# Two batches out of step through an attention projection, a norm and a recurrence

**Trace summary.** One profiled execution on the slowest core, in us unless ns is written; L12 is line 12 of the kernel. 1 busy time (PEld: TensorE's weight loads), 2 busy tenths in 40 slices (PEclk: granted clock), 3 DMA queues, 4 the chain that ended last, 5 costly groups with the idle time before them and its releaser, 6 DMA issues. The chain is left out here.

```text
span 941.1 us, 11162 instructions
## 1 busy us (share of the span) xinstructions
PE 881.2 (94%) x3920; PEld 536.5 (57%) x3920; DVE 580.7 (62%) x872; ACT 485.4 (52%) x705; POOL 176.2 (19%) x206
## 2 busy tenths in 40 slices
PE   4889999999999987999999999998888899999998
PEld 3556555555555434444445878774335667777775
DVE  3578756756877317277778874464554656556554
ACT  2523666565566653566664765436544424454332
POOL 9411233233122311000002350000015600000000
PEclk9989999999999997999999999997997999999999
DMA  4042243343354116000000000113646100000000
GB/s 138 15 76 48 45 81 56 74 77 65 70 107 80 37 36 242 0 0 1 0 1 2 20 0 1 34 35 82 128 94 177 49 1 24 1 1 23 0 23 23
DMA packets 21879, 46.28 MB, mean 49 GB/s; under 512 B 7896, under 2 KB 10840, under 8 KB 21440
## 3 DMA queue, kind: packets, MB, share of 16 engines
q1 hardware_dynamic: 19136, 43.17, 20.4%
q10 hardware_dynamic: 2080, 1.27, 0.6%
q0 software_dynamic: 608, 1.12, 0.5%
HBM read 17.03 MB, written 2.29 MB: 21 GB/s over the span
## 5 line engine op out<-in xcount | busy, mean ns | idle before, releaser
L1143 DVE TENSOR_REDUCE part_max<-psum 128x4 f32<-128x512 f32 x288 | 185.5, 686 | 76.3 <-PE psum L1643 57.2
L852 ACT ACTIVATE prob<-psum 128x1024 f32<-128x1024 f32 (+1 forms) x192 | 145.5, 809 | 85.5 <-PE psum L1665 85.0
L1643 PE MATMUL psum<-k,nat_hi 128*128 128x512 f32 x288 | 118.5, 452 | 6.5 <-DVE part_max L1143 5.0
L1665 PE MATMUL psum<-q,k 128*128 128x512 f32 (+3 forms) x384 | 96.8, 354 | 1.4 <-ACT prob L852 1.4
L1032 ACT ACTIVATE silu<-psum,wt_bias 128x512 f32<-128x512 f32 x64 | 40.5, 684 | 108.2 <-PE psum L358 94.3
L1643 PEld LDWEIGHTS psum<-k,nat_hi 128*128 128x128 f32 x288 | 51.6, 190 | 66.3 <-issue 52.9
L1682 PE MATMUL psum<-prob,vq 128*32 128x512 f32 (+3 forms) x768 | 81.8, 498 | 1.3 <-POOL prob L690 1.2
L690 POOL TENSOR_SCALAR_AFFINE_SELECT prob<-prob 128x256 f32<-128x256 f32 x128 | 52.3, 416 | 155.9 <-ACT prob L852 154.6
L1665 PEld LDWEIGHTS psum<-q,k 128*128 128x128 f32 x384 | 65.0, 189 | 22.3 <-ACT prob L852 11.6
L1514 DVE TENSOR_TENSOR masked_lo<-masked,masked_hi 128x1024 fp32r<-128x1024 f32 x32 | 41.9, 1311 | 40.8 <-ACT masked_hi L1039 40.8
L356 PE MATMUL psum<-tree_hi,wt_hi 128*128 128x512 f32 x128 | 53.9, 421 | 5.1 <-issue 3.5
(11 more groups left out here) (167 smaller groups left out, 1616.4 us busy)
## 6 DMA issues: line engine op xcount, KB each, us to landing
k<-nat_hi SPq DMA_DIRECT2D x92, 64.0 KB, 2.3
xq<-xq_b SPq DMA_DIRECT2D x36, 128.0 KB
q<-nat_hi SPq DMA_DIRECT2D x32, 128.0 KB, 2.3
wt<-in_wt SPq DMA_DIRECT2D x8, 512.0 KB, 4.2
nrm<-in_xT SPq DMA_DIRECT2D x4, 512.0 KB, 5.4
k<-nat_lo SPq DMA_DIRECT2D x32, 64.0 KB, 2.3
q<-nat_lo SPq DMA_DIRECT2D x16, 128.0 KB, 2.3
nrm<-stage SPq DMA_DIRECT2D x32, 64.0 KB, 2.3
```

The lines of the kernel that those rows point to most:

```text
L852: act.activation(prob[:, s % 2, p, :, q0:CH], psum[:, 2 * p:2 * p + 2, q0:CH], ACT.Exp, scale=SCALE)\
L1143: dve.tensor_reduce(part_max[:].rearrange("q (j p i) k -> q p j i k", j=2, p=2)[:, :, :, i, kt], bank(5 + unit_slot[n, u] % 3).rearrange(" ...
L1643: mm = pe.matmul(heads, rounded(nat_hi[:, m, i * P:(i + 1) * P]), k1[:, qd, :, kt * P:(kt + 1) * P], start=True, stop=i != kt)
L1665: mm = pe.matmul(bank(2 * p + j)[:, q0:CH], k2[:, qd, p, j, kt * P:(kt + 1) * P], q2[:, qd, p, c * CH + q0:(c + 1) * CH], start=True, stop ...
```

**Old kernel.**

- median of 3 runs: 955.22 us (949.08 to 955.23)
- the profiled execution: 942.79 us, span 941.1 us
- busy TensorE matmul, VectorE, ScalarE, GpSimd: 94%, 62%, 52%, 19% of the span
- mean granted TensorE clock: 0.973
- first matmul of the output projection: 341.80 us from the start of the span
- first matmul of the recurrence: 394.28 us
- first matmul of the feed-forward part: 515.01 us

**Reference program.**

```python
        attn = attn @ out_w + out_b
        x = x + attn
        ctx = attn.reshape(b * s, d)
        xs = _ln(x, g1, b1).reshape(b * s, d)
        vs = jnp.zeros_like(xs)

        def step(carry, _):
            xs, vs = carry
            u = jnp.tanh(ctx @ w_ctx + xs @ w_x + b_inl)
            vn = vs + DT * (u - xs - vs)
            xn_ = xs + DT * vn
            return ((xn_, vn), None)
        (xs, vs), _ = jax.lax.scan(step, (xs, vs), None, length=NUM_ITERS)
        x = x + xs.reshape(b, s, d)
        h = _ln(x, g2, b2)
        h = jax.nn.gelu(h @ ff_w1 + ff_b1, approximate=False)
        x = x + (h @ ff_w2 + ff_b2)
```

**Patch.**

`skewed` goes, and each engine's program from the output projection to the recurrence is written out. Chunk 0 and 1 are taken through the second norm and into the recurrence while chunks 2 and 3 are normalised. `SCAN` is the new order of the recurrence: chunks 0 and 1 run one step ahead of chunks 2 and 3 until the end, so it ends with chunks 2 and 3 alone. `done_at` and `again_at` give the semaphore counts in that order. The output projection of chunks 2 and 3 uses banks 4 and 7, the second norm alternates between banks 5 and 6, and its scratch is the buffer of `x0`, whose load now waits for that norm's last variance. The feed-forward weights are split two pieces per step, in steps 1 to 4. The third norm of chunk 0 goes further inside the recurrence: mean after step 7 of chunk 1, variance after that of chunk 2, its deviation on ScalarE between the tanh of chunk 2 and that of chunk 3. On ScalarE, the square of chunk 1 moves behind the keys of the context.

```diff
         ln1 = Norm(0, nrm, None, 0, res, lambda c: c, ("out", "scaled"))
-        ln2 = Norm(1, res, res1, 1, nrm, lambda c: (5, 6, 4, 7)[c], ("scaled",), "g1",
-                   scratch=scratch2)
+        ln2 = Norm(1, res, res1, 1, nrm, lambda c: 5 + c % 2, ("scaled",), "g1",
+                   scratch=x0)
...
+        SCAN = [(0, 0), (0, 1)] + [at for n in range(1, NITER) for at in ((n, 0), (n - 1, 2), (n, 1), (n - 1, 3))] \
+            + [(NITER - 1, 2), (NITER - 1, 3)]
+        AGAIN = [(n, c) for n, c in SCAN if n < NITER - 1]
+
+        def done_at(n, u):
+
+            return 2 * SCAN.index((n, u // 2)) + u % 2 + 1
+
+        def again_at(n, u):
+
+            return 2 * AGAIN.index((n, u // 2)) + u % 2 + 1
...
+        def out_bank(c, m):
+
+            return 2 * c + m if c < 2 else (4, 7)[m]
...
         def pieces_in(n):
 
-            return range(n, min(n + 1, NITER - 1)) if n != NITER - 2 else range(NITER - 2, NITER)
+            return range(2 * n - 2, 2 * n) if 1 <= n <= NITER // 2 else range(0)
...
+            sp.wait_ge(ln2.var, ln2.at + NCH)
             sp.dma_start(x0[:], a["xT"]).then_inc(x0_in, 16)
...
-            skewed((first_state, 5), (context_term, 6), (deviation(ln2), 3), (square(ln2), 2), (attention_out, 0))
...
+            attention_out(0)
+            attention_out(1)
+            square(ln2)(0)
+            deviation(ln2)(0)
+            square(ln2)(1)
+            context_term(0)
+            attention_out(2)
+            first_state(0)
+            deviation(ln2)(1)
+            context_term(1)
+            square(ln2)(2)
+            attention_out(3)
+            first_state(1)
+            deviation(ln2)(2)
+            square(ln2)(3)
+            deviation(ln2)(3)
+            first_state(2)
+            drive_chunk(0, 0)
+            drive_chunk(0, 1)
+            set_chunk(0, 0)
+            context_term(2)
+            set_chunk(0, 1)
+            first_state(3)
+            for n, c in SCAN[2:]:
+                drive_chunk(n, c)
+                if n < NITER - 1:
+                    set_chunk(n, c)
+                if (n, c) == (1, 0):
+                    context_term(3)
+                if (n, c) == (1, NCH - 1):
                     act.wait_ge(wff_in, 16)
-                for i in pieces_in(n):
-                    act.activation(rounded(wff_hi[:, piece(i)]), wff[:, piece(i)], ACT.Copy).then_inc(wff_h, 1)
+                if c == NCH - 1:
+                    for i in pieces_in(n):
+                        act.activation(rounded(wff_hi[:, piece(i)]), wff[:, piece(i)], ACT.Copy).then_inc(wff_h, 1)
+                if (n, c) == (NITER - 1, 1):
+                    square(ln3)(0)
+                if (n, c) == (NITER - 1, 2):
+                    deviation(ln3)(0)
...
-            deviation(ln3)(0)
-            square(ln3)(1)
             third_high(0)
             context_keys()
+            square(ln3)(1)
             act.sem_inc(gelu, 4)
             act.sem_inc(ff2_ps, 1)
             deviation(ln3)(1)
...
-            skewed((normalize_late, 0), (scale(ln2), 5), (invert(ln2), 4), (total_squares(ln2), 3), (center(ln2), 2),
-                   (add_attention, 1), (total(ln2), 1))
...
+            add_attention(0)
+            total(ln2)(0)
+            center(ln2)(0)
+            add_attention(1)
+            total(ln2)(1)
+            total_squares(ln2)(0)
+            normalize(2)
+            center(ln2)(1)
+            invert(ln2)(0)
+            normalize(3)
+            total_squares(ln2)(1)
+            scale(ln2)(0)
+            add_attention(2)
+            total(ln2)(2)
+            invert(ln2)(1)
+            center(ln2)(2)
+            total_squares(ln2)(2)
+            scale(ln2)(1)
+            add_attention(3)
+            total(ln2)(3)
+            invert(ln2)(2)
+            center(ln2)(3)
+            scale(ln2)(2)
+            total_squares(ln2)(3)
+            invert(ln2)(3)
+            advance_chunk(0, 0)
+            advance_chunk(0, 1)
+            scale(ln2)(3)
+            look_back_chunk(0, 0)
+            look_back_chunk(0, 1)
+            for n, c in SCAN[2:]:
+                if (n, c) == (NITER - 1, 1):
                     center(ln3)(0)
-                if c == 3:
+                if (n, c) == (NITER - 1, 3):
+                    invert(ln3)(0)
+                    scale(ln3)(0)
+                    third_low(0)
+                advance_chunk(n, c)
+                if n < NITER - 1:
+                    look_back_chunk(n, c)
+                if c == NCH - 1:
+                    for i in pieces_in(n):
+                        split_low(i)
+                if (n, c) == (NITER - 1, 0):
+                    add_state(0)
+                    total(ln3)(0)
+                if (n, c) == (NITER - 1, 1):
                     total_squares(ln3)(0)
-                for u in (2 * c, 2 * c + 1):
-                    advance(last, u)
-                if c < 2:
-                    add_state(c)
-                    total(ln3)(c)
+                if (n, c) == (NITER - 2, 3):
+                    add_state(1)
+                    total(ln3)(1)
             center(ln3)(1)
-            invert(ln3)(0)
-            scale(ln3)(0)
-            total_squares(ln3)(1)
-            third_low(0)
             dve.wait_ge(w_late, 16 * 4)
             context_values()
+            total_squares(ln3)(1)
             dve.sem_inc(res4, 2)
...
+            def out_project(c):
+                pe.wait_ge(attn_ready, c + 1)
+                if c == 3:
+                    pe.wait_ge(ctx_ready, 6)
+                for m in range(KT):
+                    for k in range(KT):
+                        mm = pe.matmul(bank(out_bank(c, m)), w3[:, k, m * P:(m + 1) * P], nrm[:, k, cols_of(c)],
+                                       start=k == 0, stop=k == 1)
+                    mm.then_inc(op_ps, 1)
...
-            skewed((project(w3, 0, nrm, attn_ready, 1, op_ps, lambda c: 2 * (c % 2), ctx_ready), 0),
-                   (spread_out(ln2), 4), (variance(ln2), 3), (mean(ln2), 1), (context_part, 5))
...
             def advance(n, c):
-                pe.wait_ge(y_ready, UNITS * n + 2 * c + 2)
                 if n == 0:
+                    pe.wait_ge(begun, 2 * c + 2)
                     pe.wait_ge(c_ready, 2 * c + 2)
                 else:
-                    pe.wait_ge(z_set, UNITS * (n - 1) + 2 * c + 2)
+                    pe.wait_ge(y_ready, done_at(n - 1, 2 * c + 1))
+                    pe.wait_ge(z_set, again_at(n - 1, 2 * c + 1))
...
+            out_project(0)
+            out_project(1)
+            mean(ln2)(0)
+            context_part(0)
+            mean(ln2)(1)
+            variance(ln2)(0)
+            out_project(2)
+            spread_out(ln2)(0)
+            variance(ln2)(1)
+            context_part(1)
+            pe.wait_ge(ln2.scaled, 2)
+            mean(ln2)(2)
+            out_project(3)
+            spread_out(ln2)(1)
+            variance(ln2)(2)
+            pe.wait_ge(wx01_ready, 1)
+            advance(0, 0)
+            pe.wait_ge(ln2.scaled, 4)
+            mean(ln2)(3)
+            spread_out(ln2)(2)
+            advance(0, 1)
+            variance(ln2)(3)
+            context_part(2)
+            spread_out(ln2)(3)
+            advance(1, 0)
+            context_part(3)
+            for n, c in SCAN[3:]:
+                advance(n, c)
+                if (n, c) == (NITER - 1, 1):
+                    mean(ln3)(0)
+                if (n, c) == (NITER - 1, 2):
+                    variance(ln3)(0)
+            spread_out(ln3)(0)
             pe.wait_ge(u_ready, UNITS * NITER - 2)
             mean(ln3)(1)
-            variance(ln3)(0)
-
             pe.wait_ge(w_late, 16 * 4)
             for m in range(KT):
                 for k in range(KT):
                     mm = pe.matmul(context_bank(m), wx4[:, k, D + m * P:D + (m + 1) * P], ctx_t[:, k, :],
                                    start=k == 0, stop=k == 1)
                 mm.then_inc(xk_ps, 1)
```

More of the change, by code:

```diff
@@ L183, in layer @@
         s_scan.close()
[L184 to L187, removed]
         s_late = ExitStack()
@@ L254, in layer @@
         den_in = [sem(f"den_in{b}") for b in range(BATCH)]
+        begun = sem("begun")
         xq_ps, xq_hi_s, xq_free, xk_ps, xk_hi_s, xk_free, xv_ps, xv_done = [
@@ L337, in slot_free @@
             return bank_users[at - 3]
[L339 to L345, removed]
         def cols_of(c):
@@ L868, in attention_out @@
                     act.wait_ge(op_ps, 2 * c + m + 1)
-                    act.activation(attn_o[:, m, cols_of(c)], bank(2 * (c % 2) + m), ACT.Identity, bias=v_("bo", m))\
+                    act.activation(attn_o[:, m, cols_of(c)], bank(out_bank(c, m)), ACT.Identity, bias=v_("bo", m))\
                         .then_inc(ctx_ready, 1)
@@ L877, in first_state @@
                     act.activation(nrm[:, k, cols_of(c)], nrm[:, k, cols_of(c)], ACT.Identity,
```

(67 more changed lines are left out.)

**After the run.** Faster: a run takes 1.1% less time than it did.

| | before | after |
|---|---|---|
| median of 16 runs each | 950.36 us (939.98 to 955.23) | 938.63 us (934.34 to 945.70) |
| ratio | | 0.9894, 95% interval 0.9875 to 0.9913 |
| the profiled execution | 942.79 us, span 941.1 | 942.11 us, span 940.4 |

A forecast was written before the change was run, and what follows sets the result against it. The prediction took TensorE to set the pace: 14.8 us filled, less 2.5 for a new stall and 3 for low clock, gave 9.3, about 9.5 us less: 945.7 us, 80% range 939 to 952.

The forecast's parts named there:

- the recurrence steps get no shorter: Recurrence on TensorE: a step is 32 matmul records without a gap, 13.7 us, which a new order of chunks cannot shorten.
- all 14.8 us of idle time and low clock: First output projection to first recurrence matmul: moved norm, context and recurrence matmuls fill nearly all 14.8 us on TensorE.
- the predicted new stall of 2.5 us: Ahead of step 1 of chunk 0: TensorE's list ends about 2.5 us before ScalarE's work is done.
- the clock behind that stall costs 3 us more: Behind the new stall ahead of step 1 of chunk 0: low clock may cost another 3 us.
- the end brings nothing net: Recurrence to feed-forward part: start about 8 us after instead of 10, offset by two added table switches and an idle gap.
- The sum: Whole change: 14.8 - 2.5 - 3 = 9.3, taken as about 9.5 us less.
- the base that the gain was taken off: Whole kernel before the change: 955.22 us, a median of three, from which the forecast gain was subtracted.

**Why the prediction was right in its mechanism and wrong in its time.**

The main cause of the measured gain is that TensorE idles less, and in the profile no longer runs at low clock, between the first output projection and the end of the recurrence. In the two profiles that stretch takes 152.8 us instead of 163.2, though 0.8 us of the third norm moved into it; its idle time falls from 8.0 to 2.6 us, and its granted clock rises from 0.96 to 1.00. Runs made on one occasion, all with VectorE's first instruction moved out of the way of GpSimd's memsets, take this apart. The kernel before took 942.9 us. With only batch 0's norm and context product laid into the wait for the softmax divisors, the recurrence still behind all four chunks and the third norm in its old place, it took 937.3, 5.6 less (the new buffers and weight splits came along with this). With the recurrence matmuls laid among the norm stages of batch 1 as well it took 929.1, 8.2 less again. In the profiles the stretch is 3.6 and then 7.8 us shorter. So both parts of the new front count, the second more.

The whole change with that instruction moved took 935.1, 7.8 less than the kernel before with the same edit. A few of the 11.7 us between the two medians may therefore be chance at the start of the kernel.

- That the recurrence steps get no shorter, and that the gain lies ahead of them: right. A chunk's product takes 3.43 us there before and after.
- That nearly all 14.8 us of idle time and low clock ahead of the recurrence would be filled: right. The idle time left in the stretch is 0.60 us ahead of the projection of chunk 2 and the predicted new stall of 2.5 us ahead of step 1 of chunk 0, which measured 1.98.
- That the clock behind that stall costs 3 us more: mis-sized. It was called a cost that may come and went into the sum in full. In the profile of the changed kernel it cost nothing (3.67 us for the product behind the stall), nor in those of three kernels with small edits to it. In that of the changed kernel with only the bias scaling moved, the same 1.98 us were followed by a product of 5.37 us, 1.7 more. Behind this gap the clock may or may not fall.
- That the end brings nothing net, since the feed-forward part waits for the square of chunk 1 and starts about 8 us behind the recurrence: the wait is right, and the start came after 6.7 us. With the release ahead of the square it came after 4.4. The end saved 3.3 us (6.7 instead of 10.0), but the first chunk of the feed-forward part, mostly by low clock, gave 2.1 back (31.2 us instead of 29.1), and 0.8 us of the third norm had moved into the recurrence. That is near nothing net in the code concerned.
- The sum was written as 9.3 and taken as 9.5 us. Measured are 10.1 us by the ratio (0.9894 on 950.36, 8.3 to 11.9 by its interval) and 11.7 between the medians; in the profiles the code from the first output projection to the end of the feed-forward part is 11.6 us shorter. The gain fits, and was put somewhat low.
- **The step that failed is the base that the gain was taken off:** 955.22 us, a median of three. Over 16 runs the kernel before takes 950.36, between 940 and 955. That is 4.9 of the 7.1 us by which 945.7 was too high; the other 2.2 are in the gain, where the 3 us for the clock were too much. From 950.36 the sum gives 940.9, inside the range of 939 to 952 that was named, while 938.6 lies just below that range. Without the 3 us it gives 938.1; that this comes so near is partly luck, as the open point below shows. The trace of before, a run of 942.79 us, stood beside the 955 and said that the kernel scatters by 12 us; the prediction did not ask why. Part of the answer is at the start: VectorE's first small instruction waits until the first or the second of two memsets of 6.9 us ends, 1.75 or 8.62 us in the two profiles. With that instruction moved, the kernel before took 942.9 us instead of 949.7, and still scattered by 9 us.

One thing stays open. With the third norm put back to its old place the kernel took 929.1 us against 935.1 on one occasion, with ratios of 0.9800 (0.9739 to 0.9861) and 0.9862 (0.9812 to 0.9913) to the kernel before. On another it took 932.6, at a ratio of 0.9879 (0.9835 to 0.9924) against 0.9894 for the change as it is. The profiles of the first pair differ by 0.3 us from the first output projection to the end of the feed-forward part, by 2.7 us ahead of it and by 4.1 us behind, in code that is the same in both. Whether the earlier third norm sets the clock back in later stages, or this is chance, is not settled; no measured time showed a gain from it.

**What to carry to other kernels.**

Where TensorE is the limit and the chain of a norm leaves it short gaps, independent matmuls of the next stage, laid between the links, win the gap and the slow matmuls behind it; batches out of step supply them. Here this took the idle time of the stretch from 8.0 to 2.6 us. Read the spread of the times before you subtract from a median, and look for its cause in code that the change does not touch. When two profiles are compared, compare stage by stage between marks that both have: here the spans differ by 0.7 us and the stage by 10.4.

**What the runs showed of the hardware that was not expected.**

- A VectorE scaling of 128x2 elements, issued during a GpSimd memset of 128x8192, waited until that memset ended (1.75 us, ending at 8.0), or lost to the next memset as well (8.62 us, ending at 14.9), and all of VectorE's work behind it waited too. With it moved away, a sum of two SBUF operands ran in 0.68 us during the same memset. The Trainium skill, SBUF — State Buffer, section "Who interferes with whom", says that a VectorE instruction in a two-port mode and a GpSimd instruction exclude each other for the whole instruction, and that one with two SBUF inputs clashes only with GpSimd instructions that read. The trace agrees on the second (0.68 us beside a memset, which reads nothing) and fits the first, though no row shows in which mode the scaling ran. That the waiting instruction can also lose to the next memset, the profile of the changed kernel shows.
- The same gap of 1.98 us was followed by matmuls at full rate in four profiles (3.67 us for a product) and by slow ones in a fifth (5.37 us). Behind a wait of 0.96 us in the feed-forward part they fell from 0.23 us apart to 0.43, the upper and the lower of the two levels, 2.4 and 1.2 GHz.
